# The second sum of a mixture of experts begun on ScalarE instead of VectorE

## What was changed

In each half 0, ScalarE writes expert 1's output, scaled by its share, from PSUM into `acc2`; VectorE did this in its second of four steps. VectorE waits for that copy (`first_share`) before the three steps left to it. ScalarE's copy stands in its walk one step behind TensorE's unit, as VectorE's work does. The counts of the semaphore `acc` are changed to seven a tile.

```diff
--- before.py
+++ after.py
@@ -150,7 +150,7 @@
     o_ready=4, sq_ready=2, ms_ready=2, rms_ready=2, o_scaled=4, r3_ready=4, f_stats=4, f_var=2, f_scaled=2, f_eps=2,
     f_rstd=2, f_norm=4, f_ready=4, f_high=4, f_low=4, gl_ready=2, route=19, route_exp=1,
     pe_s=24, pe_num=12, pe_state=10, pe_tn=6, pe_tat=4, pe_o=4, pe_fback=4, pe_gate=2,
-    cnt_ready=1, cnt_t=4, silu_ready=24, hidden_ready=24, high_ready=12, low_ready=12, shared_added=4, acc=96,
+    cnt_ready=1, cnt_t=4, silu_ready=24, hidden_ready=24, high_ready=12, low_ready=12, shared_added=4, first_share=12, acc=84,
     chunk_done=4, pe_cnt=4, pe_in=24, pe_shared=4, pe_exp=24,
 )
 STORES = 4 * 16
@@ -360,6 +360,10 @@
         def q_bank(p, first, second):
 
             return second + 2 * first if p == 0 else second
+
+        def sums_of(units):
+
+            return units // 2 * (2 * EG - 1) + units % 2 * (EG - 1)
 
         def hidden_banks(p):
             return (6, 7, 4, 5) if p == PAIRS - 1 else (6, 7)
@@ -524,7 +528,7 @@
                         s, i, half = expert_unit(n)
                         if half and i % TPC == TPC - 1:
                             c = i // TPC
-                            pool.wait_ge(*after("acc", p, 24 * (sc(s, c) + 1)))
+                            pool.wait_ge(*after("acc", p, sums_of(2 * TPC) * (sc(s, c) + 1)))
                             dst = kept[p % 3][s][0:TOK, c * TPC:(c + 1) * TPC, :]
                             TT(dst, dst, acc2[c][0:TOK, :, :], ALU.add).then_inc(S["chunk_done"], 1)
 
@@ -873,7 +877,7 @@
                         pe.wait_ge(*after("low_ready", p, (s + 1) * 2 * len(PARTS)))
                     before = n - HIDDEN_UNITS - SHARED_UNITS
                     if before >= 2:
-                        pe.wait_ge(*after("acc", p, EG * (before - 1)))
+                        pe.wait_ge(*after("acc", p, sums_of(before - 1)))
                     elif half:
                         pe.wait_ge(*after("shared_added", p, 4))
                     dst = PS[0:TOK, 6 + half, :]
@@ -1068,6 +1072,15 @@
                         act.wait_ge(*after("hidden_ready", p, n - 1))
                         A(h_hi[s][hh][:, PARTS[pt]], h_exp[expert_count(n - 2) % 4][:, :],
                           ACT.Identity).then_inc(S["high_ready"], 1)
+                    if n > HIDDEN_UNITS + SHARED_UNITS and not expert_unit(n - 1)[2]:
+
+                        s, i, _ = expert_unit(n - 1)
+                        before = n - 1 - HIDDEN_UNITS - SHARED_UNITS
+                        act.wait_ge(*after("pe_exp", p, before + 1))
+                        if i % TPC == 0 and (p or s):
+                            act.wait_ge(*after("chunk_done", p, i // TPC + 1 if s else 0))
+                        A(acc2[i // TPC][0:TOK, i % TPC, :], PS[0:TOK, 6, D:2 * D], ACT.Identity,
+                          scale=comb[0:TOK, s * NT + i, 0, 1:2]).then_inc(S["first_share"], 1)
                     if shared_unit(n) and not shared_unit(n)[2]:
                         s, c, _ = shared_unit(n)
                         act.wait_ge(*after("pe_cnt", p, sc(s, c) + 1))
@@ -1434,18 +1447,18 @@
                     if i % TPC == 0 and half == 0:
                         dve.wait_ge(*after("shared_added", p, sc(s, i // TPC) + 1))
                     sums = held[s][0:TOK, i, :], acc2[i // TPC][0:TOK, i % TPC, :]
-                    for e in range(EG):
+                    if half == 0:
+
+                        dve.wait_ge(*after("first_share", p, before // 2 + 1))
+                    for e in (range(EG) if half else (0, 2, 3)):
                         src = PS[0:TOK, 6 + half, e * D:(e + 1) * D]
                         share = comb[0:TOK, s * NT + i, half, e:e + 1]
                         dst = sums[e % 2]
-                        if half or e >= 2:
-                            dve.wait_ge(*after("acc", p, EG * before + e - 1))
-                        if half == 0 and e == 1:
-                            if s and i % TPC == 0:
-                                dve.wait_ge(*after("chunk_done", p, i // TPC + 1))
-                            V.tensor_scalar(dst, src, share, None, ALU.mult).then_inc(S["acc"], 1)
-                        else:
-                            V.scalar_tensor_tensor(dst, src, share, dst, ALU.mult, ALU.add).then_inc(S["acc"], 1)
+                        if half:
+                            dve.wait_ge(*after("acc", p, sums_of(before) + e - 1))
+                        elif e == 2:
+                            dve.wait_ge(*after("acc", p, sums_of(before) + 1))
+                        V.scalar_tensor_tensor(dst, src, share, dst, ALU.mult, ALU.add).then_inc(S["acc"], 1)
 
                 def unit(n):
                     if n < HIDDEN_UNITS:
```

## The computation

```python
h_expert = _swiglu(flat @ expert_in_w.T)                     # tokens x 256
comb = zeros((S, E)).at[rows, disp].add(topv)
routed = cnt @ expert_out_bias
for e in range(E):
    routed = routed + comb[:, e:e + 1] * (h_expert @ expert_out_weight[e].T)
return out_shared + routed
```

## The kernel as it stood

| | |
|---|---|
| median of 3 runs | 631.73 us (627.4 to 632.29) |
| the profiled execution | 631.91 us, span 630.1 us |
| TensorE matmul (PE) busy | 558.4 us, 89% |
| VectorE (DVE) busy | 479.9 us, 76% |
| ScalarE (ACT) busy | 252.3 us, 40% |
| GpSimd (POOL) busy | 199.8 us, 32% |
| mean granted TensorE clock | 0.946 |
| chain that ended last | PE 55%, DVE 29%, ACT 7%, issue 4%, POOL 3% |

### Its profile

The page is one execution under the profiler, slowest core; times in us unless marked ns, Lnnn a source line. Parts: engine busy times, 40 slices in busy tenths (PEclk is TensorE's granted clock), DMA queues, the critical chain, the costliest instruction groups (busy, mean ns, idle before and its releaser), DMA issues.

```text
span 630.1 us, 10388 instructions
## 1 busy us (share of the span) xinstructions
PE 558.4 (89%) x3648; PEld 404.5 (64%) x3648; DVE 479.9 (76%) x1616; ACT 252.3 (40%) x632; POOL 199.8 (32%) x272
## 2 busy tenths in 40 slices
PE   5768879985999999989999999989899989979996
PEld 2435555554665688657667676767466866768774
DVE  0688787669689579998997679998876488885475
ACT  1538771184424544472435541573224420146000
POOL 1451263115415140335325121335323232044011
PEclk9987969997699999999999999999889999989998
DMA  7100000000010000000000000000000000000000
GB/s 285 49 2 1 2 0 2 2 2 1 1 50 1 2 1 2 2 24 2 25 2 2 1 2 0 2 26 0 26 1 1 2 1 0 26 25 1 2 25 24
DMA packets 8209, 9.75 MB, mean 15 GB/s; under 512 B 364, under 2 KB 6366, under 8 KB 8158
## 3 DMA queue, kind: packets, MB, share of 16 engines
q1 hardware_dynamic: 8008, 9.03, 4.5%
q10 hardware_dynamic: 150, 0.06, 0.0%
HBM read 6.03 MB, written 3.06 MB: 14 GB/s over the span
## 4 chain that ended last, share of the span: by engine, by line
PE 55%; DVE 29%; ACT 7%; issue 4%; POOL 3%; DMA 1%; POOLq 0%; SPq 0%; DVEq 0%; ACTq 0%
PE PS L726 7%; PE PS L883 5%; PE PS L885 4%; PE PS L884 4%; PE PS L838 4%; PE PS L861 3%; DVE sm L1245 3%; PE PS L750 3%; PE PS L839 3%; PE PS L840 3%; PE PS L550 3%; PE PS L575 2%; DVE kept L1448 2%; DVE st L1109 2%; DVE kept L1307 2%
## 5 line engine op out<-in xcount | busy, mean ns | idle before, releaser
L883 PE MATMUL PS<-w_hi,h_hi 128*125 128x512 f32 x192 | 82.4, 429 | 11.2 <-DVE acc L1448 11.1
L1448 DVE SCALAR_TENSOR_TENSOR kept<-PS,comb,kept 125x128 f32<-125x128 f32 x192 | 66.4, 346 | 18.6 <-PE PS L885 18.5
L885 PE MATMUL PS<-w_hi,h_lo 128*125 128x512 f32 x192 | 76.6, 399 | 0.0
L884 PE MATMUL PS<-w_lo,h_hi 128*125 128x512 f32 x192 | 76.3, 397 | 0.0
L1245 DVE TENSOR_TENSOR sm<-PS,weights 125x500 f32<-125x500 f32 x96 | 60.5, 672 | 19.7 <-PE PS L726 18.3
L838 PE MATMUL PS<-f_hi,w_hi 128*128 128x250 f32 x192 | 63.2, 329 | 6.3 <-DVE h_shared L1420 3.6
L476 POOL TENSOR_TENSOR q_own<-q,weights 128x500 f32<-128x500 f32 x48 | 51.0, 1072 | 53.1 <-PE PS L726 53.1
L1064 ACT ACTIVATE sil<-PS 128x250 f32<-128x250 f32 x96 | 36.1, 380 | 71.4 <-PE PS L840 69.4
L726 PE MATMUL PS<-q_own,k 64*125 64x500 f32 x192 | 57.7, 653 | 3.4 <-POOL q_own L476 2.1
L883 PEld LDWEIGHTS PS<-w_hi,h_hi 128*125 128x125 f32 x192 | 35.9, 187 | 36.5 <-DVE acc L1448 28.1
L839 PE MATMUL PS<-f_lo,w_hi 128*128 128x250 f32 x192 | 55.5, 289 | 0.0
(11 more groups left out here) (207 smaller groups left out, 1228.0 us busy)
## 6 DMA issues: line engine op xcount, KB each, us to landing
x<-x_cm SPq DMA_DIRECT2D x6, 375.0 KB, 3.8
out<-kept SPq DMA_DIRECT2D x6, 312.5 KB
kept<-wsplit SPq DMA_DIRECT2D x4, 384.0 KB, 8.9
weights<-wpack SPq DMA_DIRECT2D x1, 884.0 KB, 7.6
sm<-x_cm SPq DMA_DIRECT2D x2, 375.0 KB, 5.8
weights<-wpack SPq DMA_DIRECT2D x1, 456.0 KB, 3.7
out<-kept SPq DMA_DIRECT2D x7, 61.5 KB
out<-kept SPq DMA_DIRECT2D x2, 187.5 KB
```

The costliest lines, as they stand in the source:

```text
L883: mm(dst, hi, part("expert_out", 0, col, col + BANK), start=hh == 0, stop=False)
L884: mm(dst, hi, part("expert_out", 1, col, col + BANK), start=False, stop=False)
L885: last = mm(dst, lo, part("expert_out", 0, col, col + BANK), start=False, stop=hh == 1)
L1448: V.scalar_tensor_tensor(dst, src, share, dst, ALU.mult, ALU.add).then_inc(S["acc"], 1)
```

## Expected

It took TensorE to pace the last twelve first halves and 14 of the other 36, VectorE the remaining 22. Terms +2.0, +2.4, -3.1 and +1 us sum to +2.3 us; forecast 634 us, range 627 to 640 us.

## On the chip

The edit cost 2.6% of the run time.

| | before | after |
|---|---|---|
| median | 630.44 us (4 runs, 627.40 to 632.29) | 645.19 us (4 runs, 644.07 to 647.33) |
| ratio after / before | | 1.0258, 95% interval 1.0210 to 1.0307 |
| span of the profiled execution | 630.1 us | 643.0 us |
| VectorE busy | 479.9 us | 471.6 us |
| ScalarE busy | 252.3 us | 268.3 us |

The account below looks back on a forecast made before the run.

Parts of the forecast that it names:

- TensorE has no slack where it fills the two banks by turns: Undisturbed expert products: VectorE's sums end at 602.99, just ahead of the weight load at 603.05 that waited for them.
- The release grows by 0.17 us: First halves: from the bank's completion to its release 1.33 us against 1.16, with ScalarE's copy at 0.28 us.
- the last twelve tiles: Last twelve first halves, taken as TensorE-paced: 12 x 0.17 = +2.0 us.
- Of the 36 earlier tiles 14 are paced by TensorE: Other 36 first halves: 14 taken as TensorE-paced, +2.4 us, and 22 as VectorE-paced, -3.1 us.
- The gain: 22 earlier first halves, where VectorE is behind: its share falls from 1.04 to 0.90 us, 0.14 us saved, -3.1 us.
- One microsecond for copies that queue behind ScalarE's other work: VectorE waits for what ScalarE has ahead of a copy, such as the run of squares: +1 us allowed.
- The dependent pair of steps: VectorE's first half: third expert's sum directly follows the first's and needs its result, 0.34 us + 0.04 us instead of 0.26.
- The way to the other side: All 36 earlier units hand their time on and relief removes some of TensorE's 23.7 us weight-load waits: near 627 us.

## Looking back

### Why the prediction was wrong

The prediction was 634 us with a range from 627 to 640, and gave 18% to a loss of over 1%. Measured were 645.19 us, 2.6% slower. The direction of its sum was right, the size was not. The main cause of the loss: in every first half VectorE's first step now waits for ScalarE's copy, and with it the time until TensorE may write that PSUM bank again, the bank's release. With the copy and the wait added but none of VectorE's four steps removed, the kernel took 655.75 us, against 630.91 for the kernel before beside it. With the step removed and neither copy nor wait, it took 625.93 us.

The wait costs in two ways. Copy and hand-over stand in series between TensorE's last product and VectorE's first step: among the last pair's tiles this took the release from 1.22 to 1.54 us and a tile from 2.90 to 3.24 us. And in the first two pairs, where ScalarE also works on other stages, the copies begin late: 16 of these 24 began over 0.3 us after their bank was full. From the first to the last unit of each pair the four pairs took 16.16 us more in all. 48 tiles at 0.34 us would make 16.3 us, but that agreement is luck, since the pairs grew by 3.2, 6.2, 3.1 and 3.8 us, and for different reasons.

- *TensorE has no slack where it fills the two banks by turns.* Right. At the end of the kernel VectorE's steps ended just ahead of the weight load that waited for them, and what is added to the release is seen in TensorE's pace: 0.32 us more release made the tile 0.34 us longer. With VectorE taking experts 0, 3, 2 instead of 0, 2, 3 a stall of 0.13 us in the release was taken out, and the tile fell from 3.24 to 3.12 us.
- *The release grows by 0.17 us.* The mechanism was right, the size was half of what came. The copy was put at 0.28 us after an operation that reads SBUF and writes PSUM; the copy reads PSUM and writes SBUF, and took 0.37. The hand-over to VectorE was put at 0.03 us, the gap between dependent operations within VectorE; between the two engines it is 0.09 to 0.13 us (the copy ends at 614.19, VectorE starts at 614.28; 0.13 where it ends at 605.73 and VectorE starts at 605.86). With those two, the forecast's 1.33 us becomes about 1.49 us, and with 0.04 us until TensorE's start it is the 1.54 measured. For the last twelve tiles the forecast was +2.0 us; their stretch grew by 3.8.
- *Of the 36 earlier tiles 14 are paced by TensorE and lose 0.17 us each, and 22 are paced by VectorE and gain 0.14 us each, -3.1 us.* The gain is the step that failed. It rested on VectorE being busy for 14.91 of 15 us in one stretch of the first pair. With the 1 us of the next point, the forecast for these 36 tiles was +0.3 us in all; the three stretches that hold them grew by 12.4 us, and none of them gained. Taking the step off VectorE, without a new wait, shortened all four stretches together by 0.2 us, and by 1.6 us over the 40 tiles in which both executions had a granted clock of 1.00; an execution with only a ScalarE operation added that nobody waits for differed from before by 0.67 us in one tile alone, so even that is partly scatter. VectorE full over some microseconds doesn't say that less of its work there is worth time, and here the wait took back more than the relief gave.
- *One microsecond for copies that queue behind ScalarE's other work.* This term failed too: it was far too small. One copy stood behind a 1.22 us activation and the sum began at 378.05 us, where with the copy one step earlier it began at 376.74. With all copies one step earlier the kernel took 639.93 us and the stretches grew by 11.7 in place of 16.2 us. Among the first two pairs' tiles in which the kernels before and after and this one all had a granted clock of 1.00, 18 of them, the growth fell from 4.7 to 0.4 us. So there nearly all of it is queueing, while in the last two pairs (20 such tiles) the growth stayed, 6.7 us in place of 6.8, and is the wait itself. A ScalarE operation of the same size in the same place that nobody waited for left the kernel at 629.99 us: what costs is that VectorE waits, not that ScalarE works.
- *The dependent pair of steps.* The forecast had its price right, 0.38 us where 0.39 was measured, in place of 0.26, but by itself it doesn't make the kernel slower: with that pair and no copy a tile at the end took 2.88 us. Behind the wait it adds its part, as the order 0, 3, 2 shows: 0.12 us a tile at the end, and 2.9 us over the 40 tiles in which the kernels compared had a granted clock of 1.00.
- *The way to the other side*, near 627 us if VectorE's relief were handed on, didn't come about. At the end of the kernel little could be won at the outset: twelve products 0.23 us apart are 2.76 us, and a tile took 2.90, so by this estimate at most 0.14 us a tile was to be had. With the step removed and no wait it took 2.88.

The change makes VectorE's first step wait for the copy, though expert 0's sum doesn't need it; both read PSUM bank 6. The Trainium skill, "PSUM — Partial Sum Buffer", section "PSUM bank collisions raise a hardware error", says that two engines must not touch one bank in the same 32 partitions at a time, even at different columns, ScalarE's and VectorE's reads included. No run here lets the two run side by side.

The Trainium skill, "Perfetto Trace Analysis", section "Optimizing Scalar/DVE Operations", says that if VectorE is saturated, moving work to ScalarE may make sense. Here VectorE was busy 76% of the span and the move cost 14.75 us, so the condition has to be read at the place of the work. Among the last pair's tiles VectorE sat idle for 0.30 us before a unit's sums in the kernel before (ahead of 601.87 us), and the moved step came back as 0.47 us of copy and hand-over in front of them. But in the first pair, where VectorE was busy for 14.91 of 15 us, the move cost time too.

### What to carry to other kernels

Where one engine empties a double buffer that another fills, the figure to hold against the filler's pace is the time from full to free, not the emptier's busy time. Work that is split between two engines that read the buffer one after the other is laid end to end: where the release sets the pace, it pays only if what leaves the first engine is more than the second's operation and one hand-over between engines (here 0.13 us left the release and 0.47 came in). Where the second engine has other work in its walk, look also at when it can begin: one place earlier took away nearly all of the loss of the first two pairs in the tiles of equal clock. Before such a move, subtract the filler's own floor from the pace seen (here 2.90 - 2.76 us): that is the most that can be won. And compare stretches at equal granted clock, tile by tile if need be.

### What the runs showed of the hardware

- ScalarE's 125x128 copy out of PSUM into SBUF took 0.368 us, an activation of the same size from SBUF into PSUM (with an accumulated sum) 0.28 us, and one from SBUF into SBUF with half-precision output 0.402 us. They differ in more than where they read and write, so no run says which side sets the time.
- VectorE's steps start 0.26 us apart at a span of 0.34 us each when they don't depend on each other, and 0.39 us apart when the second needs the result of the first and waits for its semaphore (614.28 and 614.67).
- At the first tile of the second pair VectorE began 0.49 us after ScalarE's copy had ended, with the change and with the copy one step earlier (377.56 to 378.05, and 376.25 to 376.74), against 0.09 to 0.14 us at the other first halves for which it sat waiting. With all four steps left on VectorE it was 0.14 us there too. No run tells why.
- One tile of the first pair, with 61 matmuls each time, took 9.98 us at a granted clock of 1.00 in the kernel before, 10.61 at 1.00 with the change and 11.80 at 0.73 with the copy one step earlier; 1.00 is the upper of TensorE's two levels, 2.4 GHz.
